# Storing a table of node rows from GpSimd with indirect scatters instead of from ScalarE's queue

## The chip, the cores and the metric

The kernel runs on one core of a Trainium2 chip. The metric is the device time of one execution in microseconds (us). The engines are TensorE (PE, with PEld for its weight loads), VectorE (DVE), ScalarE (ACT), GpSimd (POOL) and SyncE (SP). A name with a q behind it, as ACTq, is the queue of that engine, on which it issues transfers.

## The reference

One layer of a graph network runs over 6,250 nodes of 256 features and 100,000 edges, all in float32.

```
h   = relu(layernorm(x))
rbf = exp(-0.5 * ((d - centers) / (|widths| + 1e-5))**2) * env(d)       # 64 per edge
W   = silu(silu((silu(rbf@w1+b1)@w2+b2)@f1+fb1)@f2+fb2)@f3+fb3          # 256 per edge
msg = (h[dst] @ node_w + node_b) * W
agg = segment_sum(msg, src)
out = layernorm(h + agg) * ln_g + ln_b
return x + out * sigmoid(out @ gate_w + gate_b)
```

## The kernel before

Three stages follow one another, each engine with its own instruction stream and semaphores between them.

**The node stage.** The nodes are padded to 6,400 and taken in ten groups of 640: 128 partitions with five rows each (`G_T = 5`). For each group `g`, SP loads x, DVE takes the layernorm statistics, ACT writes h (L557), PE transposes it, ACT copies the transpose, PE multiplies by `node_w`, and ACT copies the product from PSUM into the buffer `og[slot]` with three activations (L571, 512, 512 and 256 columns), each of which raises `hn_ready`. There are three slots, so group `g` uses the buffer of group `g - 3`. Then ACT waits for its own three copies and issues one transfer of the 640 rows to the table `hn_tab` in HBM (L573), which raises `hn_free[slot]`. The loops of the engines go through `node_loop`: three groups written out, two rounds of three in a hardware loop, and the rest written out. ACT handles the store of group `g - 2` while it is at group `g`.

In the same stage SP stores h into the first aggregation table (L390), and POOL clears the second one with one transfer of zeros per group (`clear`, L442). Four of these (`N_EARLY`) go out as h of the group becomes ready. Then POOL waits for all ten stores of `hn_tab` (`hn_free`), as the gathers read any row of it.

**The edge stage.** The edges go in 98 superchunks of 1,024. For each, POOL issues eight indirect gathers of 128 rows from `hn_tab` (L454) and, two superchunks behind, eight indirect scatters of 128 rows with an add into the two aggregation tables alternately (L474). `superchunk` interleaves them, gather then scatter. POOL issues the 16 gathers of the first two superchunks, then the six clears left, and goes on. The first scatter waits until every clear has landed (`zeroed`) and every store of h too. A scatter also waits for the last one into its table (`scat`). PE, ACT and DVE work out W and the messages. DVE multiplies W by the gathered rows (L955), and ACT copies sums out for the scatter (L617). All of these have buffers for two superchunks.

**The last stage** adds the two tables, and does the second layernorm, the gate and the output, again over ten groups. The change doesn't touch it.

Of the kernel before, what the change touches and what calls it, by code (L numbers as in the profile page):

```python
# [36 lines left out]
P = 128  # L37
# [6 lines left out]
G_T = 5  # L44
G_ROWS = G_T * P
N_GROUPS = 10
SLOTS = 3
# [23 lines left out]
I32 = mybir.dt.int32  # L71
ALU = mybir.AluOpType
# [4 lines left out]
def build(nc, x, src_cols, src_rows, dst_cols, dist, centers, widths, w1, b1, w2t, b2, f1, fb1,  # L77
          f2, fb2, f3, fb3, node_w, node_b, ln_g, ln_b, gate_w, gate_b, out):
    with ExitStack() as ctx:
        def sb(name, shape, dt=F32):  # L80
            return ctx.enter_context(nc.sbuf_tensor(name, shape, dt))
# [4 lines left out]
        def sem(name):  # L86
            return ctx.enter_context(nc.semaphore(name))


        hn_tab = nc.dram_tensor("hn_tab", [N_PAD, HID], F32).ap()  # L90
# [64 lines left out]
        def groups(t, first, n=SLOTS, at=0):  # L155

            return [t[:, at + i * G_LEN:at + (i + 1) * G_LEN].rearrange("p (t h) -> p t h", t=G_T) for i in range(first, first + n)]
# [4 lines left out]
        og = groups(work, SLOTS)  # L162
# [7 lines left out]
        f_x = groups(x_sb, 0)  # L170
        f_o = groups(work, 2 * SLOTS)
        f_T = groups(work, 3 * SLOTS, 1) + groups(stage, 0, 2)
        st6 = sb("st6", [P, G_T, 6])
        st2 = [sb(f"st2{i}", [P, G_T, 2]) for i in range(SLOTS)]
        var_e = sb("var_e", [P, G_T])
# [33 lines left out]
        p_step = sem("p_step")  # L209
        pool_pass = sem("pool_pass")  # L210
        ve_pass = sem("ve_pass")
        p_const = sem("p_const")
        x_in = [sem(f"x_in{i}") for i in range(SLOTS)]
        hn_free = [sem(f"hn_free{i}") for i in range(SLOTS)]
        h_out = [sem(f"h_out{i}") for i in range(SLOTS)]
        zeroed = sem("zeroed")
        v_env = sem("v_env")
        a_env = sem("a_env")
        env_ok = sem("env_ok")
# [8 lines left out]
        h_ready = sem("h_ready")  # L228
# [3 lines left out]
        hn_ready = sem("hn_ready")  # L232
# [12 lines left out]
        out_free = [sem(f"out_free{i}") for i in range(SLOTS)]  # L245
# [34 lines left out]
        SLOT_USES = [len(range(i, N_GROUPS, SLOTS)) for i in range(SLOTS)]  # L280
# [3 lines left out]
        hn_v = hn_tab.rearrange("(g p t) h -> g p t h", p=P, t=G_T)  # L284
# [11 lines left out]
        def wait_past(engine, semaphore, n):  # L296

            if not isinstance(n, int) or n > 0:
                engine.wait_ge(semaphore, n)  # L299

        def node_loop(eng, step, extra):

            for g in range(SLOTS):
                step(g, g // SLOTS, g % SLOTS)
            with eng.Fori(1, N_GROUPS // SLOTS) as it:
                for slot in range(SLOTS):
                    step(it * SLOTS + slot, it, slot)
            for g in range(N_GROUPS // SLOTS * SLOTS, N_GROUPS + extra):
                step(g, g // SLOTS, g % SLOTS)

        def before(n, slot, d):

            return n + (slot - d) // SLOTS, (slot - d) % SLOTS
# [13 lines left out]
        def exists(c, last=N_CHUNK):  # L327

            return not isinstance(c, int) or 0 <= c < last
# [94 lines left out]
        def _(pool):  # L424
# [7 lines left out]
                               base=0, pattern=[[-1, P]], channel_multiplier=1).then_inc(p_const, 1)  # L432

            pool.affine_select(out=upto[:], in_=upto[:], compare_op=ALU.is_ge, fill=0.0,
                               base=0, pattern=[[-1, P]], channel_multiplier=1).then_inc(p_const, 1)
# [3 lines left out]
            def clear(g):  # L439

                for i in range(1, N_TAB):
                    pool.dma_start(agg_v[i][g], zeros).then_inc(zeroed, 16)  # L442


            N_EARLY = N_GROUPS * 4 // 10
            for g in range(N_EARLY):
                pool.wait_ge(h_ready, g + 1)
                clear(g)

            for i in range(SLOTS):  # L450
                pool.wait_ge(hn_free[i], 16 * (SLOT_USES[i] + 1))

            def gather(s, n, q, j):
                pool.indirect_dma_start(  # L454
# [24 lines left out]
            def superchunk(s, n, q):  # L479
                if exists(s, N_SUPER):  # L480
                    pool.wait_ge(dst_in[q], 16 * (n + 1))
                for j in range(8):
                    if exists(s, N_SUPER):
                        if j % 2 == 0:
                            wait_past(pool, msg_ready, s * 4 - 8 + j // 2 + 1)
                            if not isinstance(s, int):
                                pool.sem_inc(pool_pass, 1)  # L487
                        gather(s, n, q, j)
                    if exists(s - 2, N_SUPER):
                        scatter(s - 2, n - 1, q, j)  # L490

            for s in range(2):
                superchunk(s, s // 2, s % 2)
            for g in range(N_EARLY, N_GROUPS):
                clear(g)
# [25 lines left out]
        def _(act):  # L521
            def transposed(g, T, ready, used, done):

                act.wait_ge(ready, g + 1)
                wait_past(act, used, g - 2)
                flat = T.rearrange("p t h -> p (t h)")
                for b, bank in enumerate((z1, z2[0], z2[1])):
                    n = min(512, G_LEN - 512 * b)
                    i = act.activation(flat[:, 512 * b:512 * b + n], bank[:, 0:n], ACT.Copy)
                i.then_inc(done, 1)  # L530

            def first_weights():
                for k, v in enumerate((fb3, node_b, gate_b)):
                    act.dma_start(bias_rows[:, 0, k, :], row(v, 96)).then_inc(bias_in, 16)
                act.dma_start(nw_sb[:], node_w.rearrange("(k p) n -> p k n", p=P)).then_inc(bias_in, 16)

            def squares(s0, n):

                for q in range(2):
                    act.wait_ge(d_in[q], 64 * (n + 1))  # L540
                    wait_past(act, r_ready, s0 + q - 1)
                    act.activation(u[q], d_bc[q], ACT.Square, bias=neg_cen[:]).then_inc(sq_ready, 1)

            def exps(s0):

                for q in range(2):
                    act.wait_ge(sq_ready, s0 + q + 1)
                    act.activation(u[q], u[q], ACT.Exp, scale=exp_scale[:]).then_inc(exp_ready, 1)

            def nodes(g, n, slot):  # L550
                if exists(g, N_GROUPS):

                    act.wait_ge(nrm_ready, g + 1)
                    wait_past(act, t_ready, g - 2)
                    wait_past(act, h_out[slot], 16 * n)
                    for t in range(G_T):
                        i = act.activation(hg[slot][:, t, :], xg[slot][:, t, :], ACT.Relu,  # L557
                                           bias=shift[slot][:, t:t + 1], scale=rstd[slot][:, t:t + 1])
                    i.then_inc(h_ready, 1)
                if exists(g - 2, N_GROUPS):  # L560
                    if isinstance(g, int) and g == N_GROUPS + 1:
                        act.wait_ge(v_small, 9)
                        squares(0, 0)
                        exps(0)
                    n2, slot2 = before(n, slot, 2)
                    flat = og[slot2].rearrange("p t h -> p (t h)")
                    act.wait_ge(np_ready, g - 1)
                    act.wait_ge(hn_free[slot2], 16 * (n2 + 1))
                    for b, bank in enumerate((z3[0], z3[1], wps[0])):
                        w = min(512, G_LEN - 512 * b)  # L570
                        act.activation(flat[:, 512 * b:512 * b + w], bank[:, 0:w], ACT.Copy).then_inc(hn_ready, 1)  # L571
                    act.wait_ge(hn_ready, (g - 1) * 3)
                    act.dma_start(hn_v[g - 2], og[slot2]).then_inc(hn_free[slot2], 16)  # L573
                if exists(g, N_GROUPS):
                    transposed(g, hT[slot], t_ready, np_ready, hT_ready)
                if isinstance(g, int) and g == 2:
                    act.wait_ge(v_small, 1)
                    act.wait_ge(v_env, 4)
                    act.activation(ev[1], ev[0], ACT.Sin, bias=half_pi[:], scale=-2.0 * np.pi).then_inc(a_env, 1)

            first_weights()
            for free in hn_free + out_free:
                act.sem_inc(free, 16)
            node_loop(act, nodes, 2)

            def silu1(s, q):
# [483 lines left out]
```

## Time and profile before

| What | us |
|---|---|
| median of three runs | 3017.01 |
| their spread | 3016.41 to 3023.26 |
| span of the profiled execution, first to last instruction | 3020.5 |
| POOL busy | 2246.3 (74%) |
| PE busy | 2189.1 (72%) |
| first gather of the edge stage begins | 109.42 |
| first scatter begins | 148.59 |
| last scatter begins | 2864.31 |

No time is listed for the profiled execution but its span, which lies 3.5 us above the median and inside the spread. In the rows, a busy time counts an engine's instructions. The time to landing runs from the issue of a transfer until its semaphore has its full count. "issue" as a releaser means that the engine waited for nothing that the profile shows.

### The profile page before, as it was taken

Reading aid. Unit: us, or ns where it says so; the run is one execution under the profiler, and the core shown is the slowest. Engines: PE = TensorE matmul, PEld = TensorE weight load, DVE = VectorE, ACT = ScalarE, POOL = GpSimd, SP = SyncE. Lnnn points to the kernel's source line nnn. Section 1 sums busy time; section 2 is a strip of 40 time slices with the busy share of each in tenths; the row PEclk is TensorE's granted clock in tenths of the full one; section 3 lists DMA queues with packets and bytes.
Section 4 is the critical chain, followed back from the end, with each engine's and each line's share of the span. In section 5 each row is a group of like instructions: output and inputs, shape, how many; then the busy total and the mean of one; then the engine's idle time right before and its main releaser. Section 6 shows DMA issues by size and latency. Waiting matters only on the chain.

```text
span 3020.5 us, 45046 instructions
## 1 busy us (share of the span) xinstructions
PE 2189.1 (72%) x11486; PEld 1751.2 (58%) x11486; DVE 1706.8 (57%) x4601; ACT 1602.0 (53%) x2624; POOL 2246.3 (74%) x1619
## 2 busy tenths in 40 slices
PE   5976787777777777777777777877777777787345
PEld 4665565565556556556655655655665565566334
DVE  5655555556556555555655655555565565556387
ACT  4755565555555555555555655655555555555111
POOL 0287787877787887887877887778877778878744
PEclk9987888888888888888888888888888888888667
DMA  7866556555555555555555555565565565555465
GB/s 249 237 105 122 107 106 125 110 103 123 110 105 122 111 105 121 110 111 117 111 115 112 108 120 113 105 125 110 103 124 109 104 122 111 107 121 97 68 183 164
DMA packets 239018, 364.77 MB, mean 121 GB/s; under 512 B 63664, under 2 KB 165712, under 8 KB 238992
## 3 DMA queue, kind: packets, MB, share of 16 engines
q0 software_dynamic: 153504, 218.99, 42.4%
q1 hardware_dynamic: 80560, 125.26, 14.0%
q10 hardware_dynamic: 4928, 20.22, 1.8%
q8 instruction: 11, 0.18, 0.0%
q14 instruction: 15, 0.12, 0.0%
HBM read 234.68 MB, written 129.64 MB: 121 GB/s over the span
## 4 chain that ended last, share of the span: by engine, by line
issue 43%; POOL 30%; DMA 17%; DVE 3%; POOLq 1%; PE 0%; ACT 0%; ACTq 0%; DVEq 0%; SPq 0%
POOL work L454 17%; DMA agg<-work,target 17%; POOL agg L474 13%; DVE own L1012 1%; POOLq L299 1%; DVE st L823 0%; DVE yy L845 0%; DMA work<-agg 0%; DVE work L1003 0%; DVE yy L847 0%; POOLq L498 0%; POOLq L463 0%; POOLq L487 0%; PE z3a L692 0%; DVE newton L849 0%
## 5 line engine op out<-in xcount | busy, mean ns | idle before, releaser
L474 POOL DMA_INDIRECT agg<-work,target x784 | 1332.7, 1700 | 339.1 <-issue 249.2
L454 POOL DMA_INDIRECT work<-hn_tab,dst_c x784 | 842.7, 1075 | 301.9 <-issue 227.1
L759 PE MATMUL z3a<-a_p,f_p 128*128 128x512 f32 x1176 | 466.1, 547 | 314.0 <-DVE a_p L942 301.9
L600 ACT ACTIVATE stage<-z2a,b_sb 128x512 f32<-128x512 f32 x196 | 134.9, 688 | 961.6 <-DVE a_p L942 860.9
L929 DVE TENSOR_TENSOR target<-is_dup,src_c 128x8 int32<-128x8 f32 x98 | 16.4, 167 | 1061.3 <-DMA agg<-work,target 1061.3
L759 PEld LDWEIGHTS z3a<-a_p,f_p 128*128 128x128 f32 x1176 | 284.8, 254 | 493.3 <-issue 438.6
L942 DVE TENSOR_TENSOR a_p<-stage,a_p 128x512 fp32r<-128x512 f32 x784 | 504.9, 687 | 41.8 <-issue 19.9
L711 PE MATMUL z<-work,w_sb 128*128 128x512 f32 x196 | 155.7, 887 | 368.0 <-DVE work L911 368.0
L776 PE MATMUL wa<-f_p,a_p 128*128 128x256 f32 x2352 | 352.9, 296 | 0.0
L776 PE MATMUL wb<-f_p,a_p 128*128 128x256 f32 x2352 | 351.6, 295 | 0.0
L759 PE MATMUL z3b<-a_p,f_p 128*128 128x512 f32 x1176 | 349.9, 439 | 0.0
L776 PEld LDWEIGHTS wa<-f_p,a_p 128*128 128x128 f32 x2352 | 310.4, 192 | 0.0
L776 PEld LDWEIGHTS wb<-f_p,a_p 128*128 128x128 f32 x2352 | 309.5, 192 | 0.0
L759 PEld LDWEIGHTS z3b<-a_p,f_p 128*128 128x128 f32 x1176 | 263.8, 224 | 67.9
L711 PEld LDWEIGHTS z<-work,w_sb 128*128 128x128 f32 x196 | 38.9, 248 | 407.4 <-issue 395.6
L965 DVE TENSOR_TENSOR msg_p<-work,msg_p 128x512 fp32r<-128x512 f32 x392 | 268.9, 686 | 6.7
L919 DVE SCALAR_TENSOR_TENSOR same<-src_r,src_c,upto 128x128 fp32r<-128x128 int32 x784 | 222.8, 349 | 0.0
L724 PE MATMUL z2a<-a_p,w_p 64*128 64x512 f32 x588 | 189.7, 429 | 3.9 <-DVE a_p L934 3.8
L960 DVE CAST msg_p<-work 128x512 fp32r<-128x512 f32 x392 | 178.8, 456 | 6.8
L625 ACT ACTIVATE stage<-z3a,fb_sb 128x512 f32<-128x512 f32 x196 | 136.4, 696 | 70.4 <-PE z3a L759 70.4
L955 DVE TENSOR_TENSOR work<-wb,work 128x512 f32<-128x512 f32 x196 | 133.7, 682 | 70.8 <-PE wb L776 70.6
L724 PE MATMUL z2b<-a_p,w_p 64*128 64x512 f32 x588 | 169.8, 395 | 0.0
(138 smaller groups left out, 3465.1 us busy)
## 6 DMA issues: line engine op xcount, KB each, us to landing
src_r<-src_rows SPq DMA_DIRECT2D x98, 512.0 KB, 4.8
work<-dist SPq DMA_DIRECT2D x196, 128.0 KB
work<-env_d SPq DMA_DIRECT2D x196, 128.0 KB
work<-hn_tab,dst_c POOLq DMA_INDIRECT x784, 2.9
agg<-work,target POOLq DMA_INDIRECT x784
x_sb<-x SPq DMA_DIRECT2D x10, 640.0 KB, 7.0
agg<-own SPq DMA_DIRECT2D x10, 640.0 KB, 4.6
agg<-own POOLq DMA_DIRECT2D x10, 640.0 KB, 8.7
```

The lines of the kernel that those rows point to most:

```text
L454: pool.indirect_dma_start(out=hn_g[q][j // 2][:, (j % 2) * HID:(j % 2 + 1) * HID], out_offset=None, in_=hn_tab, in_offset=bass.IndirectOff ...
L474: pool.indirect_dma_start(out=agg[i], out_offset=bass.IndirectOffsetOnAxis(ap=target[q][:, j:j + 1], axis=0), in_=summed[q][j // 2][:, (j ...
L600: act.activation(a2[m], z2[m][:], ACT.Silu, bias=b23_sb[:, m:m + 1])
L625: act.activation(a3[m], z3[m][:], ACT.Silu, bias=fb2_sb[:, m:m + 1])
L711: nc.tensor.matmul(z1[:], w1_sb[:], r_in[q][:], start=True, stop=True).then_inc(z1_ready, 1)
L724: i = nc.tensor.matmul(z2[m][:], w23_p[wi][part, m * P:(m + 1) * P], a1_p[q][ai][part, :], start=term == 0, stop=term == 2)
L759: i = nc.tensor.matmul(z3[m][:], f2_p[wi][:, kk, m * P:(m + 1) * P], a2_p[c1][ai][:, kk, :], start=kk + term == 0, stop=kk + term == 3)
L776: i = nc.tensor.matmul(o, a3_p[c2][ai][:, kk, tile * P:(tile + 1) * P], f3_p[wi][:, kk, :], start=False, stop=kk + term == 3)
L919: i = V.scalar_tensor_tensor(same[q][:, j, :], src_r[q][:, j * P:(j + 1) * P], src_c[q][:, j:j + 1], upto[:], ALU.is_equal, ALU.mult, accu ...
L942: V.tensor_tensor(a_p[k % 2][1][:, m, :], a[m], a_p[k % 2][0][:, m, :].bitcast(F32), ALU.subtract).then_inc(done, 1)
L960: V.tensor_copy(msg_p[s_half][pair][0][:], msg[pair][:]).then_inc(mhi_ready, 1)
L965: V.tensor_tensor(lo[:], msg[pair][:], hi[:].bitcast(F32), ALU.subtract).then_inc(mlo_ready, 1)
```

## The change

ACT no longer issues the stores and no longer waits for its copies. Before it overwrites `og[slot]` it waits for `row_step[slot]`. POOL gets a tile `row_i[slot]` with the row numbers of a group (three iotas at the start). For each group it waits for the three copies, issues five indirect scatters of 128 rows of 1 KB, waits until all five have landed, and adds 1,920 to the row numbers, which raises `row_step[slot]`. It clears three groups early (each ahead of that group's store) instead of four, so seven are left for after the first 16 gathers.

```
+        row_i = [sb(f"row_i{i}", [P, G_T], I32) for i in range(SLOTS)]
...
-        hn_free = [sem(f"hn_free{i}") for i in range(SLOTS)]
+        hn_out = [sem(f"hn_out{i}") for i in range(SLOTS)]
...
+        row_step = [sem(f"row_step{i}") for i in range(SLOTS)]
...
-            N_EARLY = N_GROUPS * 4 // 10
-            for g in range(N_EARLY):
-                pool.wait_ge(h_ready, g + 1)
-                clear(g)
-
-            for i in range(SLOTS):
-                pool.wait_ge(hn_free[i], 16 * (SLOT_USES[i] + 1))
+            N_EARLY = SLOTS
+            pool.wait_ge(p_step, 4)
+            for slot in range(SLOTS):
+                pool.iota(row_i[slot][:], pattern=[[1, G_T]], base=slot * G_ROWS, channel_multiplier=G_T).then_inc(row_step[slot], 1)
+
+            def store(g, n, slot):
+                if isinstance(g, int) and g < N_EARLY:
+                    pool.wait_ge(h_ready, g + 1)
+                    clear(g)
+                pool.wait_ge(hn_ready, (g + 1) * 3)
+                pool.wait_ge(row_step[slot], n + 1)
+                pool.sem_inc(pool_pass, 1)
+                for t in range(G_T):
+                    pool.indirect_dma_start(
+                        out=hn_tab, out_offset=bass.IndirectOffsetOnAxis(ap=row_i[slot][:, t:t + 1], axis=0),
+                        in_=og[slot][:, t, :], in_offset=None,
+                    ).then_inc(hn_out[slot], 16)
+                pool.wait_ge(hn_out[slot], 16 * G_T * (n + 1))
+                pool.sem_inc(pool_pass, 1)
+                pool.tensor_scalar(row_i[slot][:], row_i[slot][:], SLOTS * G_ROWS, None, ALU.add).then_inc(row_step[slot], 1)
+
+            node_loop(pool, store, 0)
...
-                    act.wait_ge(hn_free[slot2], 16 * (n2 + 1))
+                    act.wait_ge(row_step[slot2], n2 + 1)
...
-                    act.wait_ge(hn_ready, (g - 1) * 3)
-                    act.dma_start(hn_v[g - 2], og[slot2]).then_inc(hn_free[slot2], 16)
...
-            for free in hn_free + out_free:
+            for free in out_free:
                 act.sem_inc(free, 16)
```

## Rows read from the trace of the kernel before

**Rows 1.** The page: busy time by engine, and shares of the last-ending chain.

```profile
PE 2189.1 (72%) x11486; PEld 1751.2 (58%) x11486; DVE 1706.8 (57%) x4601; ACT 1602.0 (53%) x2624; POOL 2246.3 (74%) x1619
...
issue 43%; POOL 30%; DMA 17%; DVE 3%; POOLq 1%; PE 0%; ACT 0%; ACTq 0%; DVEq 0%; SPq 0%
```

**Rows 2.** Timeline of POOL: start, us, line, tile, count, idle before.

```profile
1.47 0.12 POOL L428 IOTA dump_i<- 128x1 int32 x1
...
2.86 0.29 POOL L431 TENSOR_SCALAR_AFFINE_SELECT ident<-ident 128x128 f32<-128x128 f32 x1 [0.16 <-POOL own L429]
...
45.72 0.53 POOL L442 DMA_DIRECT2D agg<-own  x1 [15.52 <-ACT own L557]
109.42 1.05 POOL L454 DMA_INDIRECT work<-hn_tab,dst_c  x1 [63.17 <-DMA hn_tab<-work]
...
128.93 1.16 POOL L454 DMA_INDIRECT work<-hn_tab,dst_c  x1 [0.30 <-issue]
130.09 3.26 POOL L442 DMA_DIRECT2D agg<-own  x6
133.65 1.01 POOL L454 DMA_INDIRECT work<-hn_tab,dst_c  x1 [0.30 <-issue]
148.59 1.65 POOL L474 DMA_INDIRECT agg<-work,target  x1 [13.93 <-issue]
...
195.73 0.99 POOL L454 DMA_INDIRECT work<-hn_tab,dst_c  x1 [0.30 <-issue]
197.02 1.59 POOL L474 DMA_INDIRECT agg<-work,target  x1 [0.30 <-issue]
198.92 0.99 POOL L454 DMA_INDIRECT work<-hn_tab,dst_c  x1 [0.30 <-issue]
```

**Rows 3.** Waits of POOL over the span: us in total, times, longest.

```profile
POOL agg L474 <- issue: 249.2, 733, 13.9
POOL work L454 <- issue: 227.1, 745, 0.3
POOL agg L474 <- DMA agg<-work,target: 89.5, 50, 3.0
```

**Rows 4.** The chain that ended last, in order of time, around the first scatter.

```profile
132.80 0.55 DMA agg<-own
133.65 1.01 POOL work L454
134.66 13.11 issue
147.81 0.78 issue
148.59 1.65 POOL agg L474
```

**Rows 5.** Timeline of ACT: the last copy of groups 0, 1, 2 and 9.

```profile
30.76 0.39 ACT L571 ACTIVATE work<-wa 128x256 f32<-128x256 f32 x1
...
46.28 0.37 ACT L571 ACTIVATE work<-wa 128x256 f32<-128x256 f32 x1
...
54.73 0.39 ACT L571 ACTIVATE work<-wa 128x256 f32<-128x256 f32 x1
...
104.75 0.39 ACT L571 ACTIVATE work<-wa 128x256 f32<-128x256 f32 x1
105.18 0.37 ACTq L573 DMA_DIRECT2D hn_tab<-work  x1
```

**Rows 6.** Instructions of four POOL lines: ns min, median, max; first and last start.

```profile
L454 POOL DMA_INDIRECT work<-hn_tab,dst_c x784: 942/989/1517, 109.4 to 2826.5; - x196
...
L474 POOL DMA_INDIRECT agg<-work,target x784: 1552/1592/2111, 148.6 to 2864.3; - x196
...
L507 POOL DMA_DIRECT2D work<-agg x10: 858/887/963, 2872.3 to 2970.4; - x10
...
L442 POOL DMA_DIRECT2D agg<-own x10: 531/550/607, 14.6 to 132.8; - x10
```

**Rows 7.** Gathers: us from issue to landing, whole span, then window 110 to 130.

```profile
DMA to landing us min/median/max: 2.6/2.9/6.2
...
work<-hn_tab,dst_c POOLq DMA_INDIRECT x16, 5.0
```

**Rows 8.** Transfers, window 134 to 148: totals, then queues with MB and share.

```profile
DMA packets 1990, 5.45 MB, mean 389 GB/s; under 512 B 636, under 2 KB 636, under 8 KB 1988
...
q0 software_dynamic: 818, 3.60, 64.5%
q1 hardware_dynamic: 1170, 1.82, 34.9%
```

## The prediction

> **What bounds the kernel now.** I read the page first: POOL and PE are busy for nearly the same share, so busy time alone doesn't say who sets the end; the chain that ended last does. Issue, POOL and DMA make up 43, 30 and 17% of it, PE none [rows 1]. The timeline of POOL shows what "issue" is: in the edge stage a gather of 0.99 us and a scatter of 1.59 us follow each other with gaps of 0.30 us, one pair in 198.92 - 195.73 = 3.19 us [rows 2]. Its waits agree: nearly all its idle time before these two lines is "issue", some 1,480 gaps of about 0.3 us, and only 89.5 us is a wait for an earlier scatter to land [rows 3]. So POOL's instruction stream is the clock of the edge stage, from the first scatter at 148.59 us to the last one at 2864.3 [rows 2, 6]. Whatever delays that first scatter delays the end by as much, as POOL has no slack behind it to make good.
>
> What releases the first scatter is therefore what matters, and there are two steps. The first gather, at 109.42 us, comes after 63.17 us of POOL idle, ended by the landing of the last store of the table [rows 2]; ACT finished group 9's last copy at 104.75 + 0.39 = 105.1 and issued its store at 105.18 [rows 5]. Then 16 gathers take until 130.09, six clears and one gather until 134.66, and the chain waits for nothing but the last clear, issued at 132.80, until 147.81; 0.78 us later the scatter begins [rows 2, 4]. From the first gather to the first scatter it is 39.2 us.
>
> **What the change removes.** ACT loses ten issues of about 0.37 us [rows 5] and a wait for its own copies. I cost this at nothing: it lies ahead of POOL's last store in the new kernel too, and POOL falls behind ACT anyway, as worked out next. If POOL kept up, it would be a gain of at most some 4 us (10 x 0.4).
>
> **What it adds on POOL.** Each group now costs POOL a serial stretch: five issues, the landing of the fifth, the wake after it, and the small add.
> - Issue of a plain scatter of 128 rows. The trace of before has none. The nearest rows are the gather (128 rows of 1 KB, no add) at 0.94 to 0.99 us and the scatter with an add at 1.55 to 1.59 [rows 6]. The direct transfers show what an add costs in issue: 0.887 us with it, 0.550 without [rows 6], a factor of 1.61; 1.59 / 1.61 = 0.99 is just the gather's price. I take the gather's. Over the first 16 gathers the step is (128.93 - 109.42) / 15 = 1.30 us, gap included [rows 2]. Bounds: 0.95 + 0.30 = 1.25 and 1.59 + 0.30 = 1.89.
> - Landing of the fifth, from its issue: gathers land after 2.9 us (2.6 at least), but after 5.0 in the stretch where 16 follow one another beside other traffic [rows 7]. The node stage has such traffic (loads of x, stores of h) and the burst is five long, so I take the middle, 3.9. Bounds 2.6 and 5.0.
> - Wake: 0.78 us from landing to the next indirect transfer [rows 4]. The add over 128x5 integers: between the iota's 0.12 and the select's 0.29 [rows 2], say 0.2. POOL goes on with the next group only behind it.
>
> Sum per group: 4 x 1.30 + 3.9 + 0.78 + 0.2 = 10.1 us; bounds 4 x 1.25 + 2.6 + 0.78 + 0.12 = 8.5 and 4 x 1.89 + 5.0 + 0.78 + 0.29 = 13.6.
>
> A page of the Trainium skill speaks against the edit in its own terms: "DMA: Bandwidth & Descriptors", Rules for kernel authors, says to coalesce many small transfers into one large one. Its section on the anatomy of one DMA gives a transfer issued by GpSimd 2.0 us plus bytes over 436 GB/s. That is an estimate of 2.3 us for 131,072 bytes, where the rows have 2.6 to 2.9 at rest, and the sum by it would be 8.5 us a group, the lower bound.
>
> **What supplies POOL.** ACT's copies are done at 46.28 + 0.37 = 46.65 for group 1, at 55.1 for group 2 and at 105.1 for group 9 [rows 5], so (105.1 - 55.1) / 7 = 7.1 us a group. POOL's 10.1 us are longer: from group 2 on the queue on POOL, not ACT, sets the pace. Group 0 (ready at 31.15) is over by 41.3, before group 1 is ready. Group 1: 46.9 to 57.0. The clear of group 2, now ahead of its store, takes 0.53 + 0.30 us to issue [rows 2], so group 2 starts at 57.8 and ends at 67.9. Seven more groups: 67.9 + 70.7 = 138.6. Group 9 is followed directly by the first gather, at about 138.6 instead of 109.4: **29 us later**. By the bounds: at 8.5 us a group, 46.9 + 8.5 + 0.8 + 8 x 8.5 = 124.2, 15 us later; at 13.6 it is 170.1, 61 us later.
>
> Behind ACT's new wait stand its copies of the transposes and the next h. Group 9's copy needs group 6 stored, which is at 138.6 - 30.3 = 108.3, some 4.5 us after that copy began before (about 103.8, as its three parts end at 105.1 [rows 5]). So PE and ACT start the edge stage some 4 us later. That costs nothing as long as the gathers start 29 us later; even at the upper bound the copy is freed 40.8 us ahead of the gathers.
>
> **The clears.** One more is left for after the 16 gathers. Its issue of 0.55 us [rows 6] lies in POOL's wait for the landing. Its 655,360 bytes at the 389 GB/s of the stretch in which the others landed [rows 8] are 1.7 us. Against it, 1.82 MB of SP's loads shared that stretch [rows 8]. SP issues them behind the gathers' landing and DVE's steps, and DVE, PE and ACT will be further ahead when the gathers come, so some of these loads will go out earlier, up to 1.82 MB / 389 GB/s = 4.7 us of them. They then crowd the gathers, which are ahead of the clears in POOL's queue, so I count at most 3 us as gained. From -3 to +1.7, I take 0: the 39.2 us from the first gather to the first scatter stay. If sums or targets were late instead, the cover would be gone; but before they were hidden behind the clears, and they are now earlier relative to the gathers.
>
> From the first scatter on nothing is edited. Sum: +29 us on the profiled execution, 3020.5 + 29 = 3049.5. This one lies 3.5 us above the median of the runs, so I forecast 3017 + 29 = **3046 us**, +1.0%. About 0.3%, some 9 us, is what a measurement of this kernel can tell from no change.
>
> **Rivals.**
> 1. *A plain scatter costs like the one with an add* (13.6 us a group): +61 + 1.7, about 3080 us. For it: both write scattered rows to HBM and read the index from a column. Against it: the direct transfers, where the add itself explains the difference. Everything from 11.5 us a group up belongs here: 46.9 + 0.8 + 9 x 11.5 = 151.2, from +42 us on.
> 2. *The store is hidden* (not slower). If POOL's stretch per group is no longer than ACT's 7.1 us, POOL stores group 8 while ACT makes group 9, and only the last group is seen: 105.1 + 0.3 + 7.1 = 112.5, +3 us, about 3020. It decides at 7.1 us a group: five issues at 1.30 are already 6.5, so the fifth would have to land and wake POOL within 0.6 + 1.3 = 1.9 us of its issue, against 2.6 + 0.78 at the least. The Trainium skill's "DMA: Bandwidth & Descriptors" has a rule on this side, in Issuing engines are not separate DMA queues: all transfers end on the same 16 DMA engines, and moving them to another issuer changes only the sequencer's issue time, usually small beside the transfer. By that rule alone the time would stay as in this rival.
> 3. *The edge stage makes it good.* If the 89.5 us of POOL's waits for scatters [rows 3] came from the start of the stage and shrank with PE and DVE further ahead, up to the whole 29 us could vanish: about 3017. Against it: 50 waits of at most 3.0 us over the whole stage look like a recurring collision in the queues, not a start-up cost.
>
> **How the numbers follow.** The forecast (8.5 to 11.5 us a group, 15 - 3 = +12 to +42, 3029 to 3059) has 0.67; rival 1 0.15; rival 2 0.09; rival 3 0.06; something unseen that makes it faster by over 9 us 0.03. Slower by over 0.3% are the forecast and rival 1: 0.82. Within 0.3%: 0.15. Faster: 0.03. The range leaves out rival 2, rival 3, the unseen gain at its foot and the far end of rival 1: 3028 to 3067.
>
> **What would show it.** POOL's timeline has ten bursts of five scatters to the table, each near 1.0 us with gaps of 0.3, and from group 2 on a period near 10 us with no idle time for ACT's copies. POOL's longest idle time in a burst is for the landing of the table's rows. The first gather starts near 139 us, seven clears near 159, the first scatter near 178, and pairs still take 3.19 us. ACT shows a new wait before its copies of the last groups. The prediction is wrong if the scatter's issue is nearer 1.6 us, if POOL waits for ACT's copies late in the stage, or if first scatter and end shift by different amounts.

## The result, and the profile after

The changed kernel takes 3048.84 us (median of four runs, 3043.28 to 3053.37) against 3016.71 for the kernel before beside it. The ratio is 1.0104, with a 95% interval of 1.0088 to 1.012: slower by 1.04%, some 31 us. 3046 was forecast, in a range of 3028 to 3067.

The profiled execution took 3043.28 us, the fastest of the four, and its span of 3041.7 us is only 21 us above the span before, 3020.5. The two kernels' single executions each spread over some 10 us, so the medians carry the verdict, and the traces say where the time went. Over two traces of each kernel (the second ones are e7 and e8 below) the span is 28.9 us longer on average: the first scatter comes 29.9 us later, the way from the first to the last scatter is 0.3 us longer, and the rest 1.3 us shorter. The chain that ended last still has the mix of [rows 1]:

```profile
issue 41%; POOL 30%; DMA 18%; DVE 3%; POOLq 1%; PE 1%; ACT 0%; ACTq 0%; DVEq 0%; SPq 0%
```

The timeline of POOL in the changed kernel, for groups 3 and 9 and the start of the edge stage, is the counterpart of [rows 2]; L460 is the new scatter, L466 the add to the row numbers, L471 the gather, L444 the clear, L491 the scatter with an add:

```profile
66.81 1.03 POOL L460 DMA_INDIRECT hn_tab<-work,row_i  x1 [0.76 <-issue]
68.14 1.00 POOL L460 DMA_INDIRECT hn_tab<-work,row_i  x1 [0.30 <-issue]
...
72.00 0.96 POOL L460 DMA_INDIRECT hn_tab<-work,row_i  x1 [0.30 <-issue]
78.05 0.23 POOL L466 TENSOR_SCALAR row_i<-row_i 128x5 int32<-128x5 int32 x1 [5.09 <-DMA hn_tab<-work,row_i]
78.90 1.01 POOL L460 DMA_INDIRECT hn_tab<-work,row_i  x1 [0.62 <-ACT work L588]
...
131.06 0.97 POOL L460 DMA_INDIRECT hn_tab<-work,row_i  x1 [0.30 <-issue]
133.65 0.46 POOL L466 TENSOR_SCALAR row_i<-row_i 128x5 int32<-128x5 int32 x1 [1.62 <-DMA hn_tab<-work,row_i]
134.39 1.15 POOL L471 DMA_INDIRECT work<-hn_tab,dst_c  x1 [0.27 <-issue]
...
154.57 3.79 POOL L444 DMA_DIRECT2D agg<-own  x7
158.66 1.03 POOL L471 DMA_INDIRECT work<-hn_tab,dst_c  x1 [0.30 <-issue]
177.34 1.66 POOL L491 DMA_INDIRECT agg<-work,target  x1 [17.65 <-issue]
```

The serial stretch is there as it was drawn. The five issues of group 3 run from 66.81 to 72.96 in steps of 1.3 us, then POOL stands still for 5.09 us until the fifth has landed, adds, and goes on. Group 9 is followed by the first gather at 134.39 us, 25.0 us later than before, and the first scatter comes at 177.34, 28.8 us later.

The waits of POOL over the span name the new wait, which the kernel before doesn't have (compare [rows 3]):

```profile
POOL agg L491 <- issue: 251.1, 725, 17.7
...
POOL agg L491 <- DMA agg<-work,target: 89.9, 51, 3.2
...
POOL row_i L466 <- DMA hn_tab<-work,row_i: 26.7, 10, 5.3
POOL hn_tab L460 <- ACT work L588: 21.9, 4, 17.2
```

Ten waits for a landing, 26.7 us in all. Only four scatters are put down as waiting for ACT's copies; 17.2 us of that is the start of group 0, and 3.0 the start of group 1. The other two, 0.62 us before group 4 (at 78.90 above) and 1.02 before group 6, are no wait for their own copies: those were done at 64.5 and 79.7 us, and POOL issued at 78.90 and 97.85. So from group 2 on POOL never waits for ACT, as forecast. The wait of scatters for scatters is 89.9 us against 89.5, so the edge stage got neither better nor worse there, and a pair in which nothing waits still takes 3.2 us (one gather starts at 179.30, the next at 182.50).

### The profile page after: what moved, and what is told of

It is laid out like the page before. It is cut to its first block, busy times and chain, and to the rows that moved or that the text cites. A ratio compares the mean times of both kernels' runs of the same rounds, so it can differ in the third digit from the quotient of the medians.

```text
span 3041.7 us, 45111 instructions
## 1 busy us (share of the span) xinstructions
PE 2201.8 (72%) x11486; PEld 1758.9 (58%) x11486; DVE 1707.6 (56%) x4601; ACT 1602.6 (53%) x2624; POOL 2294.9 (75%) x1682
## 4 chain that ended last, share of the span: by engine, by line
issue 41%; POOL 30%; DMA 18%; DVE 3%; POOLq 1%; PE 1%; ACT 0%; ACTq 0%; DVEq 0%; SPq 0%
POOL work L471 18%; DMA agg<-work,target 17%; POOL agg L491 12%; DVE own L1027 1%; POOLq L301 1%; DVE st L838 0%; DVE yy L860 0%; DMA work<-agg 0%; DVE work L1018 0%; DVE yy L862 0%; POOLq L480 0%; PE z3a L774 0%; POOLq L515 0%; PE z3a L707 0%; PE z3b L774 0%
## 5 line engine op out<-in xcount | busy, mean ns | idle before, releaser
L491 POOL DMA_INDIRECT agg<-work,target x784 | 1328.2, 1694 | 343.4 <-issue 251.1
L471 POOL DMA_INDIRECT work<-hn_tab,dst_c x784 | 841.8, 1074 | 238.9 <-issue 224.9
L944 DVE TENSOR_TENSOR target<-is_dup,src_c 128x8 int32<-128x8 f32 x98 | 16.4, 167 | 1056.0 <-DMA agg<-work,target 1056.0
L774 PE MATMUL z3b<-a_p,f_p 128*128 128x512 f32 x1176 | 357.3, 446 | 0.0
L726 PEld LDWEIGHTS z<-work,w_sb 128*128 128x128 f32 x196 | 39.2, 249 | 413.4 <-issue 396.0
```

The source lines that it names most:

```text
L471: pool.indirect_dma_start(out=hn_g[q][j // 2][:, (j % 2) * HID:(j % 2 + 1) * HID], out_offset=None, in_=hn_tab, in_offset=bass.IndirectOff ...
L491: pool.indirect_dma_start(out=agg[i], out_offset=bass.IndirectOffsetOnAxis(ap=target[q][:, j:j + 1], axis=0), in_=summed[q][j // 2][:, (j ...
L726: nc.tensor.matmul(z1[:], w1_sb[:], r_in[q][:], start=True, stop=True).then_inc(z1_ready, 1)
L774: i = nc.tensor.matmul(z3[m][:], f2_p[wi][:, kk, m * P:(m + 1) * P], a2_p[c1][ai][:, kk, :], start=kk + term == 0, stop=kk + term == 3)
```

## The experiments

Ten runs were made, of eight kernels. Theory A is the one of the prediction: POOL's serial stretch per group delays the first gather, and the rest of the kernel passes the delay on. Theory B puts the loss on the 50 small transfers and the seventh late clear. In the table, the first gather and the first scatter with an add are from each kernel's trace, and the time is a median; the kernel before stood at 3018.41 beside the first four experiments, and at 3017.3 beside the next two.

| Kernel | First gather | First scatter | Time, us | Ratio to before |
|---|---|---|---|---|
| before | 109.4 | 148.6 | 3016.71 | |
| changed | 134.4 | 177.3 | 3048.84 | 1.0088 to 1.012 |
| e1, no landing wait | 107.3 | 149.6 | 3020.7 | 0.9992 to 1.0015 |
| e2, a wait after each scatter | 223.5 | 265.5 | 3134.21 | 1.0373 to 1.0411 |
| e3, direct store from POOL | 105.1 | 147.4 | 3010.1 | 0.9966 to 0.9991 |
| e4, before with three early clears | 107.7 | 148.6 | 3015.66 | 0.9988 to 1.001 |
| e5, before with ten early clears | 113.0 | 140.4 | 3016.07 | 0.9983 to 1.0012 |
| e6, direct store, ten early clears | 107.1 | 134.2 | 3005.9 | 0.9956 to 0.998 |

**e1: the same 50 scatters, without the wait for each group's landing.**

```
-            for slot in range(SLOTS):
-                pool.iota(row_i[slot][:], ...)
+            pool.iota(row_i[:], pattern=[[G_ROWS, N_GROUPS], [1, G_T]], base=0, channel_multiplier=G_T).then_inc(row_step, 1)
...
-                pool.wait_ge(hn_out[slot], 16 * G_T * (n + 1))
-                pool.sem_inc(pool_pass, 1)
-                pool.tensor_scalar(row_i[slot][:], row_i[slot][:], SLOTS * G_ROWS, None, ALU.add).then_inc(row_step[slot], 1)
...
-                    act.wait_ge(row_step[slot2], n2 + 1)
+                    wait_past(act, hn_out[slot2], 16 * G_T * n2)
```

The groups' loops on POOL and ACT are written out in it, the add of each group is gone too, and POOL waits for all landings once, ahead of the gathers.

> The stores stay on POOL, five scatters a group, but POOL doesn't wait for them to land group by group: the row numbers of all ten groups are made at the start, and ScalarE itself waits for the landing before it overwrites a buffer. Theory A (POOL's serial stretch in the node stage, landing and wake above all, delays the first gather, and the edge stage passes the delay on): a group costs POOL 5 x 1.28 + 0.3 = 6.7 us, under ScalarE's 7.1, so the first gather comes near 105.5 + 5.2 + 2.5 + 0.8 = 114 us instead of 134.4, the first scatter near 157, the time near 3017 + 5 = 3022 (3016 to 3028). Theory B (the loss comes from the 50 small transfers themselves and the seventh late clear, not from POOL's waiting): first scatter still near 175, time near 3045.

POOL's timeline in e1, group 4, the start of group 5, the end of group 9 and the edge stage's start (L458 the scatter, L466 the gather, L486 the scatter with an add):

```profile
65.11 0.97 POOL L458 DMA_INDIRECT hn_tab<-work,row_i  x1 [0.36 <-ACT work L583]
...
70.21 0.97 POOL L458 DMA_INDIRECT hn_tab<-work,row_i  x1 [0.30 <-issue]
72.57 0.97 POOL L458 DMA_INDIRECT hn_tab<-work,row_i  x1 [1.38 <-ACT work L583]
...
104.58 0.97 POOL L458 DMA_INDIRECT hn_tab<-work,row_i  x1 [0.30 <-issue]
107.25 0.99 POOL L466 DMA_INDIRECT work<-hn_tab,dst_c  x1 [1.70 <-DMA hn_tab<-work,row_i]
...
149.57 1.65 POOL L486 DMA_INDIRECT agg<-work,target  x1 [15.91 <-ACT work L628]
```

A group now costs 5 x 1.28 = 6.4 us of issue. POOL waits for ACT's copies again (1.38 us before the group at 72.57), the last scatter is issued at 104.58 and the first gather follows at 107.25, earlier than before and 7 us ahead of my expectation. (The scatter at 149.57 is put down to ACT, but ACT's first sums were done by 138.7; it waits for the clears, as before.) The time is that of the kernel before within its interval, 0.9992 to 1.0015. All 50 small transfers are still there, so theory B falls: what costs is POOL's waiting between them, with the add behind it. e1 doesn't part the wait from the add; e2 adds waits alone.

**e2: the landing waited for after every scatter.**

```
                     ).then_inc(hn_out[slot], 16)
-                pool.wait_ge(hn_out[slot], 16 * G_T * (n + 1))
+                    pool.wait_ge(hn_out[slot], 16 * (G_T * n + t + 1))
+                    pool.sem_inc(pool_pass, 1)
```

> The changed kernel, with POOL waiting for the landing after each of the 50 scatters instead of after each fifth: forty waits more, the same transfers. Theory A: a scatter then costs its landing (2.4 to 3.6 us) and a wake of 0.75, some 3.7, a group 19 us, the first gather near 32 + 10 x 19 = 222 us, the first scatter near 265, and the end moves by as much less about 4 us: near 3130 us (3105 to 3155). Theory B: the transfers are the same, so no more than 3060.

The rows of the table in e2, first the scatters and then what waited for them (from the view of one tile), and POOL's first gather and scatter:

```profile
L460 POOL DMA_INDIRECT hn_tab<-work,row_i x50: 958/980/1182, 32.5 to 220.2; - x50
...
POOL hn_tab L460: 114.7, 40
...
POOL row_i L466: 16.4, 10
```

```profile
223.50 1.04 POOL L471 DMA_INDIRECT work<-hn_tab,dst_c  x1 [0.46 <-issue]
...
265.47 1.66 POOL L491 DMA_INDIRECT agg<-work,target  x1 [16.68 <-issue]
```

The forty new waits are 114.7 us long in all. Against the changed kernel the first gather comes 89.1 us later, less than that sum, as 10.3 us of the old waits (26.7 to 16.4) and most of the gaps between the issues fall away. The first scatter is 88.1 us later and the median 85.4. Against the kernel before the first gather is 114.1 us later and the first scatter 116.9; the time is longer by 3.92% (3.73 to 4.11), some 118 us. Within the spread of single executions, a delay of the first scatter reaches the end one for one, over a dose four times that of the change.

**e3: one plain transfer of 640 rows from POOL in place of five scatters**, with the landing wait, the add and the three early clears as in the changed kernel.

```
-                for t in range(G_T):
-                    pool.indirect_dma_start(...).then_inc(hn_out[slot], 16)
-                pool.wait_ge(hn_out[slot], 16 * G_T * (n + 1))
+                pool.dma_start(hn_v[g], og[slot]).then_inc(hn_out[slot], 16)
+                pool.wait_ge(hn_out[slot], 16 * (n + 1))
```

> The changed kernel, with one plain transfer of 640 rows issued by POOL in place of the five scatters; POOL's wait for the landing, its add and the clears stay. Theory A: a group costs the landing of 640 KB from POOL (6.0 to 8.7 us as the clears show), a wake of 0.75 and the add, some 7.5 to 9.5, against 9 to 10 with five scatters; first gather between 115 and 130 us, time between 3025 and 3043. If the five issues are what costs: 0.55 us instead of 6.4 would take the first gather to about 112 and the time to about 3020. Theory B (small transfers): time back near 3020 as well, but with the first gather still late.

POOL's timeline in e3, groups 3 and 9 and the first scatter (L459 the store, L462 the add, L487 the scatter with an add):

```profile
60.21 0.57 POOL L459 DMA_DIRECT2D hn_tab<-work  x1 [0.76 <-issue]
65.84 0.22 POOL L462 TENSOR_SCALAR row_i<-row_i 128x5 int32<-128x5 int32 x1 [5.06 <-DMA hn_tab<-work]
66.61 0.57 POOL L459 DMA_DIRECT2D hn_tab<-work  x1 [0.56 <-issue]
...
104.30 0.22 POOL L462 TENSOR_SCALAR row_i<-row_i 128x5 int32<-128x5 int32 x1 [4.08 <-DMA hn_tab<-work]
...
147.38 1.65 POOL L487 DMA_INDIRECT agg<-work,target  x1 [15.59 <-issue]
```

My expectation under theory A, 3025 to 3043, missed. I took the landing from the clears (6.0 us at least and 8.7 at the median in the kernel before), and the store lands sooner: after 5.5 us at the median, 3.3 to 8.4 over the ten. The stretch above is then 66.61 - 60.21 = 6.4 us, and from group 2 to group 9 it is 6.6 on average, (99.66 - 53.47) / 7, below ACT's 7.1. So POOL keeps up even with its wait, and the first gather comes at 105.1. So issues and landing wait count in the same sum: taking out the wait and the add (e1) or four of the five issues (e3) each leaves some 6.5 us of the 9.7 a group, under ACT's pace, and the whole delay is gone. The kernel is even 0.09 to 0.34% faster than before, though its first scatter is only 1.2 us earlier; the rest lies behind the first scatter (below).

**e4: the kernel before with one early clear less**, the part of the change that isn't on the store.

```
-            N_EARLY = N_GROUPS * 4 // 10
+            N_EARLY = 3
```

> The kernel before with three early clears instead of four, the only part of the change that isn't on the store. Theory A: first gather as before at 109.4 us, the seventh clear adds 1.7 us (655,360 bytes at 389 GB/s) to the way from the first gather to the first scatter, 39.2 to about 41 us; the changed kernel has 42.95 there. Time within 3 us of before, 3018. Theory B: if the clear were dear, 10 us or more.

POOL's timeline in e4, the first gather, the clears and the first scatter:

```profile
107.67 1.05 POOL L454 DMA_INDIRECT work<-hn_tab,dst_c  x1 [77.83 <-DMA hn_tab<-work]
128.13 3.78 POOL L442 DMA_DIRECT2D agg<-own  x7
148.62 1.88 POOL L474 DMA_INDIRECT agg<-work,target  x1 [15.30 <-issue]
```

From gather to scatter it is 41.0 us instead of 39.2: the seventh clear costs 1.8 us, as expected from its bytes (1.7). The first gather comes 1.8 us earlier in this trace, and the time doesn't move.

**e5 and e6: all ten clears early**, in the kernel before (e5), and in a kernel whose POOL stores each group with one direct transfer and waits for no landing (e6, made as e1 with the transfer of e3).

```
+            N_EARLY = N_GROUPS
```

> The kernel before with all ten clears issued early, so that the first scatter no longer waits for clears behind the gathers. Theory A (the first scatter sets the end): the next thing that releases the first scatter is ScalarE's first sum, near 136.5 us in the trace of before, instead of the last clear; first scatter near 137 to 140, time 3018 - 10 = 3008 (3003 to 3013). A rival: the early clears crowd the loads of x and the stores of h in the node stage, the first gather comes some 5 to 10 us later, and the time stays near 3015 to 3018.

> POOL stores each group with one plain transfer of 640 rows, waits for no landing group by group, and issues all ten clears ahead of the stores. Theory A: first gather near 105 to 108 us, first scatter near 130 to 136, time near 3000 to 3006. The rival: with all clears early the node stage is longer by 5 to 10 us, and the time is near 3010.

e5, POOL's last clear, first gather and first scatter:

```profile
93.75 0.77 POOL L442 DMA_DIRECT2D agg<-own  x1 [9.26 <-ACT own L557]
112.95 1.05 POOL L454 DMA_INDIRECT work<-hn_tab,dst_c  x1 [18.43 <-DMA hn_tab<-work]
...
140.43 2.12 POOL L474 DMA_INDIRECT agg<-work,target  x1 [3.42 <-ACT work L617]
```

e6, the last store (L453), first gather and first scatter:

```profile
102.19 0.53 POOL L453 DMA_DIRECT2D hn_tab<-work  x1 [7.28 <-ACT work L575]
107.09 1.05 POOL L458 DMA_INDIRECT work<-hn_tab,dst_c  x1 [4.37 <-DMA hn_tab<-work]
...
134.21 2.17 POOL L478 DMA_INDIRECT agg<-work,target  x1 [3.39 <-ACT work L620]
```

In e5 the first scatter is released by ACT's sum instead of a clear, 8.2 us earlier, but the first gather is 3.5 us later (5.1 earlier and 7.0 later in the second trace, e9). The time is unchanged (0.9983 to 1.0012), where theory A had forecast 10 us less: that missed, and the rival's 3015 to 3018 came true. The interval reaches down to 5 us less, so a gain as small as the second trace's lead isn't ruled out. e6 beats both kernels: 0.32% faster than before (0.2 to 0.44%), some 10 us, with the first scatter 14.4 us earlier. Its node stage has the clears as well, yet its first gather is at 107.1.

**e7 to e10: second traces**, of the kernel before, the changed one, e5 and e3, with no edit.

> The kernel before, for a second trace. How steady is the edge stage? In the first trace it takes 2715.7 us from the first scatter to the last, in the changed kernel 2711.4. Theory A's step that nothing after the first scatter changes: here again within 5 us of 2714, with the first gather within 2 us of 109.

> The changed kernel, for a second trace: first gather near 134.4 us, first scatter near 177.3, edge stage from the first scatter to the last one between 2707 and 2719 us. If the edge stage made up part of the delay by a mechanism, it would again be some 4 us shorter than that of the kernel before; if that was noise, it would not.

> The kernel with all ten clears early, for a second trace, as its first trace (3005.3 us) is the fastest of ten executions whose median is 3016.07. If the start of the edge stage is steady and its length is not, the first scatter is again near 140 us and the stage longer than the 2706.7 us of the first trace. If the node stage varies, the first scatter itself comes up to 10 us later.

> The kernel with direct stores from POOL, for a second trace: first scatter again near 147.4 us. Its edge stage took 2702.6 us, the shortest of all; if that belongs to the kernel it is again below 2706, if it is the spread of single executions it is anywhere from 2703 to 2718.

The scatters with an add in e7: duration in ns, first and last start:

```profile
L474 POOL DMA_INDIRECT agg<-work,target x784: 1552/1592/2116, 148.2 to 2856.0; - x196
```

The same row in e8:

```profile
L491 POOL DMA_INDIRECT agg<-work,target x784: 1552/1590/2118, 179.3 to 2892.1; - x196
```

The edge stage from first to last scatter took 2715.7 and 2707.8 us in the two traces of the kernel before (the second outside the 5 us I had allowed around 2714), 2711.4 and 2712.8 in those of the changed one. So there is no sign that the changed kernel makes up part of its delay there. Over all twelve traces the stage spreads from 2702.6 to 2718.0 us, e5 alone from 2706.7 to 2717.9 (with its first scatter at 140.4 and 143.5), so single executions of one kernel differ by up to 11 us there. e3's two, 2702.6 and 2705.2, are the shortest of all. From the last scatter to the end it is another 153 to 159 us, and in the second pair of traces (e7 and e10) that part holds most of e3's lead. Why e3 is faster, and why e5 gains nothing from an earlier start, stays open: the runs show only that up to 15 us move behind the first scatter, less than the 31 at issue here.

## Why the prediction was right, point by point

- **POOL sets the pace of the edge stage, and a late first scatter is a late end.** Shown by dose: +28.8 and +31.1 us at the first scatter in two traces of the changed kernel, some +31 at the end; +117 and +118 in e2. "No slack behind it" is not shown for an earlier start: e5 started 5 to 8 us earlier and gained nothing that could be measured, e6 started 14.4 us earlier and gained some 10 (6 to 13).
- **A plain scatter costs the gather's issue.** The view of the new line has 982 ns as its median, against 989 for the gather and 1592 for the scatter with an add [rows 6]. Rival 1 is out. The first line is in ns, the second in us:

```profile
L460 POOL DMA_INDIRECT hn_tab<-work,row_i x50: 960/982/1487, 32.2 to 131.1; - x50
...
DMA to landing us min/median/max: 2.4/2.9/6.1
```

- **The fifth lands after 3.9 us.** From the issue of a group's fifth scatter to the add it is 2.6 us in five groups and up to 6.3 in the others, 3.6 on average over the ten. The middle of a wide bound was close, with some luck: the long ones are among the first groups, and the last three are at the floor. Landing, wake and add together, from the fifth's issue to the next group's first, were forecast at 4.9 us and took 4.4 on average from group 2 on.
- **10.1 us a group.** From group 2's start at 56.92 to the first gather at 134.39 it is 77.5 / 8 = 9.7. The term was 0.4 us too long, which over eight groups, with group 2 starting 0.9 us sooner, puts the first gather 4.2 us ahead of the forecast 138.6. In the second trace (e8) it comes at 136.9.
- **ACT's new wait is behind the queue of POOL.** Three copies waited, 1.22, 3.50 and 5.25 us. Group 9's copy began at 107.45 instead of 103.78, 3.7 us later where 4.5 were forecast, and ACT's edge stage at 110.12 instead of 106.88, 3.2 later where some 4 were. It cost nothing, as said: the first scatter waits for the clears. The bound of 4 us on what ACT gains where POOL keeps up was too low: its last copy ends at 98.2 us in e1 and 99.0 in e3, instead of 105.1. The timeline of ACT:

```profile
88.61 0.60 ACT L588 ACTIVATE work<-z3a 128x512 f32<-128x512 f32 x1 [3.50 <-POOL row_i L466]
...
107.45 0.60 ACT L588 ACTIVATE work<-z3a 128x512 f32<-128x512 f32 x1 [5.25 <-POOL row_i L466]
...
110.12 0.69 ACT L605 ACTIVATE stage<-z,b_sb 128x512 f32<-128x512 f32 x1
```

- **From gather to scatter the 39.2 us stay: missed.** It is 42.95 us (42.5 in e8), 3.8 more, outside the bounds of -3 to +1.7. e4 gives 1.8 of it to the seventh clear. The other 2 us go, by the traces, to the loads of SP, which I had counted on the other side. They did move ahead: by SP's queue, the first of distances went out 17.0 us after the first gather instead of 20.1, and the first of the source rows 24.3 us instead of 29.8. But they fell beside the clears, which POOL issues from 20.2 us on, and not beside the gathers. Transfers in the first 12 us from the first clear on, of POOL's queue (q0) and SP's (q1), in the changed kernel and then in e4, which has seven late clears too:

```profile
q0 software_dynamic: 636, 2.62, 61.7%
q1 hardware_dynamic: 804, 1.39, 38.2%
...
q0 software_dynamic: 806, 3.44, 76.0%
q1 hardware_dynamic: 543, 0.82, 18.3%
```

and in the last 4 us before the first scatter is released, the changed kernel again first:

```profile
q0 software_dynamic: 144, 0.53, 32.7%
q1 hardware_dynamic: 202, 0.18, 13.1%
...
q1 hardware_dynamic: 656, 0.84, 56.8%
q0 software_dynamic: 144, 0.54, 33.3%
```

The second number is MB. At the start POOL's queue moves 0.82 MB less in the changed kernel, 2.1 us at the 389 GB/s of [rows 8], while SP's moves 0.57 MB more. At the end POOL's queue moves the same in both, and e4 has SP's loads beside it that the changed kernel has behind it already. e1, e2, e3, e8 and e10 agree: with the first distances 16.6 to 18.4 us after the first gather the way takes 42.0 to 43.0 us, against 19.8 and 41.0 in e4. No run moves the loads alone, so this is read from the traces and not tested.

The two errors, 4.2 us too late at the first gather and 3.8 us too little behind it, cancel at the first scatter (178 forecast, 177.3 found). That is luck, and the total was better than its terms. Rival 2, the hidden store, is what e1 and e3 turn the kernel into: a stretch below 7.1 us, and a time within 0.4% of before. The rule of the Trainium skill that stood beside it ("DMA: Bandwidth & Descriptors", Issuing engines are not separate DMA queues: all transfers run on the same 16 DMA engines, and another issuer saves only issue time, usually small) agrees with e3, which moves the plain store to POOL without loss. By it alone the changed kernel would have kept its time. It took 31 us more, as five issues and a landing wait a group came with the move and only together exceed ACT's pace. By the fit in the Trainium skill's "DMA: Bandwidth & Descriptors", Anatomy of one DMA, a transfer of 131,072 bytes takes an estimated 2.3 us; the scatters' floor of 2.4 us is close to it, their median of 2.9 lies above. Rival 3 is out by e2 and e8, whose first scatters come 117 and 31 us later and whose edge stages, 2709.5 and 2712.8 us, lie within those of the kernel before, 2707.8 and 2715.7.

## What to carry to other kernels

When work is moved to another engine's queue, add up its whole serial stretch there (issues, landing, wake, what follows) and compare it with the pace of its supplier: below the pace it is free, above it every round pays the difference. Let whoever next needs the buffer wait for the landing, and not the engine that issues the transfers: with the wait there (and the add gone) all of the loss was taken back, with the same 50 transfers. And look at when the work reaches the new queue: POOL's 63 us of idle time before were no room for it, as ACT hands over a group every 7.1 us and each one cost POOL 9.7.

## What the runs showed of the hardware

A plain scatter of 128 rows and a gather of the same size take POOL the same time to issue, 0.98 and 0.99 us at the median, and a scatter with an add 1.59. A direct store of 640 KB takes POOL 0.56 us to issue in e3. Behind a landing, POOL needs 0.83 us from the start of a 0.23 us integer add to its next indirect transfer (107.13 to 107.96 in the changed kernel; up to 1.25 us in another group). Scatters waited for one at a time land after 2.4 us at the median in e2, and 6.5 at most beside the node stage's other transfers.
